# A one-layer language model on one core: another order of the first part, and the output stage inside the attention program

### What is the reference?

```python
h = (emb[x] @ W + b) * sqrt(512)                 # rows of emb are 75 wide
h = h + attention(layernorm(h))                  # qkv, rotary, causal softmax, @ W_out.T + b_out
h = h + ffn(layernorm(h))

def ffn(x):
    output = expert(x, Ws1, Wsg, Ws2)            # silu(x @ w1) * (x @ wg) @ w2
    p = softmax(x @ gate_w + gate_b)
    top = top_k(p + biases, 3)                   # weights: p of the three, made to sum to 1
    return output + sum(expert(x, W1[e], Wg[e], W2[e]) * weight[e] for e in range(7))
```

### What was edited?

In `phase_a` the order of each engine's work is another: a group's rows are split ahead of a chunk of qkv weights, embeddings come ahead of `combine` and `bias`, the qkv weights arrive in three pieces a chunk with a later start of the third chunk, and the last groups of gathers stand in another place on GpSimd. `phase_c` is gone; its steps are kinds of steps of `phase_b`'s plan. Seven of its beats (-3 to 3) are spread beside the scores of the last unit, the others come after the unit's last products. The projected tile has two accumulators in place of three, and the turned tile and the logits one each in place of two. The shared expert's weights are loaded after the last products of the attention, behind the stores of the first beats.

```diff
 phase_a, SyncE
                 for c in range(DC):
-                    if c == 1:
-                        sp.wait_ge(gathered[0], QT * 16)
-                    sp.dma_start(stage[:, c, :], t["qkv_w"][c * P:(c + 1) * P, :]).then_inc(w_in[c], 16)
+                    if c in (1, 2):
+                        sp.wait_ge(gathered[c - 1], QT * 16)
+                    for j in range(3):
+                        w = slice(j * D, (j + 1) * D)
+                        sp.dma_start(stage[:, c, w], t["qkv_w"][c * P:(c + 1) * P, w]).then_inc(w_in[c], 16)
 phase_a, GpSimd
-                for n in range(QT, 3 * QT):
+                for n in range(QT, 2 * QT + 2):
                     gather(n)
...
                 root_of(0)
-                for n in range(3 * QT, TILES):
+                for n in range(2 * QT + 2, TILES):
...
                 root_of(2)
+                root_of(GT - 1)
...
-                root_of(GT - 1)
                 pool.wait_ge(wr_ok, 8)
 phase_a, TensorE
                 combine(0)
                 turn("r", 1)
+                turn("s", 0)
                 embeds(1)
                 combine(1)
-                turn("s", 0)
                 turn("r", 2)
+                embeds(2)
+                turn("s", 1)
                 combine(2)
-                embeds(2)
+                turn("r", 3)
+                embeds(3)
                 combine(3)
                 bias()
-                turn("s", 1)
-                turn("r", 3)
-                embeds(3)
                 turn("s", 2)
                 turn("s", 3)
 phase_a, VectorE (ScalarE alike)
                 low("w", 0)
+                low("r", 0)
                 weight(0)
-                low("r", 0)
+                weight(1)
                 low("r", 1)
-                weight(1)
-                weight(2)
                 scaled(0)
                 low("s", 0)
-                low("r", 2)
-                weight(3)
-                group(2)
                 dve.wait_ge(brh_ok, 1)
...
+                weight(2)
+                low("r", 2)
+                group(2)
                 scaled(1)
                 low("s", 1)
+                weight(3)
                 low("r", 3)
+                group(3)
                 for j in range(3):
...
-                group(3)
                 scaled(2)
 phase_b, the plan
+        order = [*range(TPB), *range(TPB + SPB, TILES), *range(TPB, TPB + SPB)]
+        BEATS = 4
+        def beat(i):
+            out = [("high", i + 3), ("project", (i + 2, 0)), ("normal", i), ("project", (i + 2, 1)),
+                   ("residual", i + 1), ("project", (i + 2, 2)), ("gate", i - 1), ("project", (i + 2, 3)),
+                   ("turn", i), ("project", (i + 2, 4)), ("w_split", i)]
...
         def beside(n):
...
             if n + 1 == UNITS:
-                return sorted(out + [(0.0, ("out_load", n, 0))]
-                              + [(0.3 + 0.15 * c, ("out_w", n, c)) for c in range(DC)], key=lambda step: step[0])
+                out += [(0.0, ("out_load", n, 0))] + [(0.12 + 0.06 * c, ("out_w", n, c)) for c in range(DC)]
+                for k, i in enumerate(range(-3, BEATS)):
+                    own = beat(i)
+                    out += [(0.40 + 0.085 * (k + j / len(own)), step) for j, step in enumerate(own)]
+                return sorted(out, key=lambda step: step[0])
 attend(n), the last unit
-                out += [("norm", n, (0, r)) for r in range(RECS)]
+                out.append(("w_load", n, 0))
+                parts = [("norm", n, (0, r)) for r in range(RECS)]
+                for i in range(BEATS, TILES + 1):
+                    for step in beat(i):
+                        out += [step] + parts[:1]
+                        parts = parts[1:]
```

More of the change, by code:

```diff
@@ L154, in _ @@
                 for c in range(DC):
-                    if c == 1:
-                        sp.wait_ge(gathered[0], QT * 16)
-                    sp.dma_start(stage[:, c, :], t["qkv_w"][c * P:(c + 1) * P, :]).then_inc(w_in[c], 16)
+                    if c in (1, 2):
[3 more added lines that the diff above has]
+                        sp.dma_start(stage[:, c, w], t["qkv_w"][c * P:(c + 1) * P, w]).then_inc(w_in[c], 16)
                 const["load"](sp)
-                for g in range(1, GT):
+                for g in range(2, GT):
                     sp.wait_ge(gathered[g], QT * 16)
@@ L314, in weight @@
                 def weight(c):
-                    act.wait_ge(w_in[c], 16)
+                    act.wait_ge(w_in[c], 48)
                     act.activation(wh[:, c, :], stage[:, c, :], ACT.Copy).then_inc(wh_ok, 1)
@@ L333, in _ @@
                 high("w", 0)
+                high("r", 0)
                 weight(0)
-                high("r", 0)
                 group(0)
+                weight(1)
                 high("r", 1)
-                weight(1)
+                high("s", 0)
                 group(1)
-                weight(2)
-                high("s", 0)
-                high("r", 2)
-                weight(3)
-                group(2)
                 act.wait_ge(b_in, 16)
                 act.activation(brh, brow, ACT.Copy).then_inc(brh_ok, 1)
+                weight(2)
+                high("r", 2)
+                group(2)
                 high("s", 1)
+                weight(3)
                 high("r", 3)
+                group(3)
                 for j in range(3):
@@ L444, in _, with __init__, part, chunk @@
                 dve.wait_ge(w2_ok, 1)
-def phase_b(nc, t, keep):
+MATS = 3
+class Weights:
+    def __init__(self, nc, ctx, t, rooms):
+        self.t = t
+        self.rooms = rooms
+        self.first = None
+        self.w_held = ctx.enter_context(nc.semaphore("w_held"))
+        self.W = ctx.enter_context(nc.sbuf_tensor("W", [P, 2, MATS, 2, DC, HID], F32R))
+        self.landed = [ctx.enter_context(nc.semaphore(f"w_landed{m}")) for m in range(MATS)]
+        self.w_hi = ctx.enter_context(nc.semaphore("w_hi"))
+        self.w_lo = ctx.enter_context(nc.semaphore("w_lo"))
+    def part(self, l, m, part):
+        return self.W[:, bass.ds(l % 2, 1), m, part, :, :].rearrange("p a c n -> p (a c n)")
+    def chunk(self, l, m, part, c):
+        return self.W[:, bass.ds(l % 2, 1), m, part, c, :].rearrange("p a n -> p (a n)")
+    def stage(self, l, m):
+        if isinstance(l, int) and l == 0:
+            return self.first[m]
+        at = 0 if isinstance(l, int) and l < 3 else l % 2 * (MATS * DC * HID)
+        return self.rooms[:, bass.ds(at + m * DC * HID, DC * HID)]
+    def load(self, sp, l, expert=None):
+        early = isinstance(l, int) and l < 4
+        for m in range(MATS):
+            if not early:
+                sp.wait_ge(self.w_lo, l * MATS + (m + 1 - 2 * MATS))
+                sp.nop().then_inc(self.w_held, 1)
+            elif l in (1, 2):
+                sp.wait_ge(self.w_lo, (l - 1) * MATS + m + 1)
+            if not (early and l == 0):
+                sp.wait_ge(self.landed[m], l * 16)
+                sp.nop().then_inc(self.w_held, 1)
+            src = self.t[("ws1", "wsg", "ws2")[m]] if expert is None else \
+                self.t[("w1", "wg", "w2")[m]][bass.ds(expert, 1), :, :, :].rearrange("a p c n -> p (a c) n")
+            sp.dma_start(self.stage(l, m).rearrange("p (c n) -> p c n", c=DC), src).then_inc(self.landed[m], 16)
+    def split_high(self, act, l, m):
+        act.wait_ge(self.landed[m], l * 16 + 16)
+        act.activation(self.part(l, m, 0), self.stage(l, m), ACT.Copy).then_inc(self.w_hi, 1)
+    def split_low(self, dve, l, m):
+        dve.wait_ge(self.w_hi, l * MATS + m + 1)
+        dve.tensor_tensor(self.part(l, m, 1), self.stage(l, m), self.part(l, m, 0).bitcast(F32),
+                          ALU.subtract).then_inc(self.w_lo, 1)
+    def wait(self, pe, l, m):
+        pe.wait_ge(self.w_lo, l * MATS + m + 1)
@@ L449, in phase_b @@
+def phase_b(nc, t, keep, logits, weights):
     vo, ident, cs = keep["q"], keep["ident"], keep["cs"]
@@ L499, in phase_b @@
         owl_ok = sem("owl_ok")
+        rt, w2 = keep["rt"][0:EMBX, :, :], keep["w2"]
+        wh, wl = ([q3t[:, 0, r, c, :] for c in range(DC)] for r in range(2))
+        order = [*range(TPB), *range(TPB + SPB, TILES), *range(TPB, TPB + SPB)]
+        ah, al = (wq.rearrange("p r n -> p (r n)")[:, i * 2 * D:(i + 1) * 2 * D].rearrange("p (u d) -> p u d", u=2)
+                  for i in range(2))
+        hid, xn = (cs.rearrange("p r n -> p (r n)")[:, i * 2 * D:(i + 1) * 2 * D].rearrange("p (u d) -> p u d", u=2)
+                 for i in range(2))
+        weights.first = [keep["e_room"].rearrange("p c n -> p (c n)"),
+                         *(pair[:, i, :, :].rearrange("p h n -> p (h n)") for i in range(2))]
+        gw = sb("gw", [P, DC, EXPERTS], F32)
+        small = sb("small", [P, 2 * 6 + 2 * 2 + 2 + 1 + EXPERTS], F32)
+        stats = small[:, 0:12].rearrange("p (u k) -> p u k", u=2)
+        mv = small[:, 12:16].rearrange("p (u k) -> p u k", u=2)
```

(153 more changed lines are left out.)

143 lines of the change are left out of this document (removed).

### What does the profiler show before the change?

How to read it: one execution, slowest core, us unless ns; L and a number is a source line. 1 busy time by engine, 2 the same in 40 slices (tenths; PEclk the granted TensorE clock), 3 DMA queues, 4 the chain that set the end, 5 groups by cost and what they waited for, 6 DMA issues and landing times.

```text
span 1231.2 us, 19712 instructions
## 1 busy us (share of the span) xinstructions
PE 1160.3 (94%) x6136; PEld 824.7 (67%) x6136; DVE 604.0 (49%) x1322; ACT 531.8 (43%) x969; POOL 380.5 (31%) x376
## 2 busy tenths in 40 slices
PE   4788999999999997998999999999999999999995
PEld 3554544444445443886788888888888888888884
DVE  4475778787777773443663555222232224222221
ACT  4356677677776763333221345222332224222221
POOL 7232333333333312101057214223233223232231
PEclk9798999999999998996999999999999999999998
DMA  4021121121211211422134568422353323333332
GB/s 162 21 69 40 31 63 42 36 52 36 53 46 27 67 36 46 170 95 78 43 93 131 173 211 275 112 57 53 69 156 56 66 52 60 62 53 69 53 57 30
DMA packets 52107, 95.37 MB, mean 77 GB/s; under 512 B 10952, under 2 KB 11208, under 8 KB 51864
## 3 DMA queue, kind: packets, MB, share of 16 engines
q1 hardware_dynamic: 35544, 60.78, 15.9%
q0 software_dynamic: 14144, 28.99, 12.8%
q10 hardware_dynamic: 2304, 4.20, 1.3%
HBM read 49.62 MB, written 27.37 MB: 63 GB/s over the span
## 4 chain that ended last, share of the span: by engine, by line
PE 51%; DVE 1%; DMA 0%; ACT 0%; issue 0%; POOL 0%; ACTq 0%; POOLq 0%; DVEq 0%
PE e_ps_g L46 16%; PE e_ps_u L46 15%; PE e_ps_y L46 15%; PE e_ps_h L1617 2%; PE e_ps_x L1580 2%; DMA out<-shared,e_pairs 0%; POOL out L1541 0%; DVE e_hs L1722 0%; ACT L1276 0%; DVE r_eqt L1303 0%; DVE r_gt L1301 0%; DVE r_gts L1305 0%; DVE r_eq L1302 0%; DVE r_rank L1306 0%; DVE e_xl L1694 0%
## 5 line engine op out<-in xcount | busy, mean ns | idle before, releaser
L1541 POOL DMA_INDIRECT out<-shared,e_pairs x54 | 86.9, 1609 | 336.3 <-ACT shared L1638 295.7
L46 PE MATMUL e_ps_g<-W,e_xh 128*128 (+1 forms) x560 | 181.7, 406 | 2.3 <-DVE e_xl L1694 2.3
L46 PE MATMUL e_ps_y<-W,e_hh 128*128 (+1 forms) x560 | 178.3, 399 | 1.8 <-DVE e_hl L1730 1.8
L46 PE MATMUL e_ps_u<-W,e_xh 128*128 (+1 forms) x560 | 172.7, 390 | 0.0
L1722 DVE TENSOR_TENSOR e_hs<-e_ps_u,e_sg 128x512 f32<-128x512 f32 x70 | 48.4, 691 | 231.9 <-PE e_ps_u L46 231.7
L788 PEld LDWEIGHTS b_sc_t<-W 97*128 97x128 f32 x384 | 68.6, 190 | 136.9 <-ACT b_e L861 83.2
L788 PE MATMUL b_sc_t<-W 97*128 97x512 f32 (+3 forms) x384 | 145.5, 408 | 8.0 <-ACT b_e L861 5.2
L861 ACT ACTIVATE b_e<-b_sc_t 128x512 f32<-128x512 f32 (+3 forms) x256 | 119.5, 485 | 70.6 <-PE b_sc_t L788 67.8
L905 DVE CUSTOM_DVE_ANT_0 b_ring<-b_ring,mask_q 128x128 f32<-128x128 f32 (+3 forms) x256 | 119.0, 517 | 31.4 <-PE b_ring L768 30.3
L46 PEld LDWEIGHTS e_ps_u<-W,e_xh 128*128 128x128 f32 x560 | 105.2, 188 | 22.1 <-issue 0.3
L768 PE MATMUL b_ring<-W 96*128 96x512 f32 (+3 forms) x384 | 114.1, 354 | 1.8 <-DVE b_mx L902 0.9
(11 more groups left out here) (210 smaller groups left out, 1848.6 us busy)
## 6 DMA issues: line engine op xcount, KB each, us to landing
shared<-in_w SPq DMA_DIRECT2D x14, 1024.0 KB, 8.0
W<-W SPq DMA_DIRECT2D x128, 64.0 KB, 2.0
W<-b_lo SPq DMA_DIRECT2D x128, 64.0 KB, 2.0
shared<-in_wg SPq DMA_DIRECT2D x7, 1024.0 KB, 8.4
out<-c_h SPq DMA_DIRECT2D x16, 256.0 KB, 2.1
xn<-c_xn SPq DMA_DIRECT2D x16, 256.0 KB, 2.0
shared<-out ACTq DMA_DIRECT2D x16, 256.0 KB, 3.3
out<-shared SPq DMA_DIRECT2D x16, 256.0 KB, 3.7
```

The lines of the kernel that those rows point to most:

```text
L46: last = pe.matmul(out, l, r, start=(i == 0), stop=(i == len(terms) - 1))
L1541: pool.indirect_dma_start(out=t["out"], out_offset=bass.IndirectOffsetOnAxis(ap=pairs[:, a.at, 0:1], axis=0), in_=y[:, a.u, :], in_offset= ...
```

### How fast was the old version?

| what | value |
|---|---|
| median of three runs | 1232.34 us |
| the profiled execution: its own time, its span | 1233.17 us, 1231.2 us |
| TensorE (PE) busy | 1160.3 us, 94% of the span |
| VectorE (DVE) busy | 604.0 us, 49% |
| ScalarE (ACT) busy | 531.8 us, 43% |
| GpSimd (POOL) busy | 380.5 us, 31% |
| mean granted TensorE clock | 0.972 of full speed |

### What was expected?

TensorE was taken to bound the kernel on both sides of the handover. Handover 9.2 us, less 1.5 for new waits, plus 1 for the first part: 8.7 us gained, so 1223.6 us, between 1214 and 1233.

### Faster or slower?

Faster: a run takes 0.52% less time than it did.

The kernel takes 1223.98 us (median of 6 runs, 1221.78 to 1226.54) against 1231.13 us before (median of 6 runs; the first three of them have the median of 1232.34 us that the prediction starts from): 7.15 us less, a ratio of 0.9948 with a 95% interval of 0.9934 to 0.9962.

A forecast was written before the change was run, and what follows sets the result against it.

The forecast's parts named there:

- the main mechanism: Handover from attention to output stage: merging removes TensorE's 6.09 us of idle time and the low clock after it, 9.2 us.
- one term, that of the first part: Before the attention: rows first start the embedding about 2 us earlier, fold and bias come later; 1 us gained, no more.
- beats beside the scores only move TensorE's time: Last unit's scores: output tiles placed there add their full time to that unit and shorten the stage behind by as much.
- The sum at the handover: Between attention and output stage: 6.1 + 3.1 = 9.2 us gained, of which 1.5 us is taken back for new waits.
- The term for new waits: Merged stages: waiting output copies or roots hold up exponentials on in-order engines, expert weights queue amid row stores; 1.5 us lost.
- exponentials held up by the output stage: In-order ScalarE, VectorE and GpSimd: a waiting copy or root delays the exponentials behind it; part of the 1.5 us.
- the 14 us of such stalls: Strongest way to slower: seven beats beside the attention each stall exponentials and TensorE by 2 us, giving 1236 us; slower 0.12.
- the lead of 2 us: First part: with rows split ahead of weights, the embedding starts about 2 us earlier.
- the longer tail: First part's end: fold and bias follow the last embedding, folded weights' splits precede the scaling; still 1 us gained overall.

The follow-up runs named there:

- the merge alone: Output stage put in the attention's program, first part in its order of before, against the kernel before: 1222.12 us, ratio 0.9942.
- the first part alone: New order of `phase_a`, output stage still in its own program, against the kernel before: 1233.02 us against 1230.35 us, ratio 1.0020.
- the fifth: Against the merge alone, first group of rows split ahead of the first qkv weight chunk on ScalarE and VectorE: 1224.07 us, ratio 0.9958 to the kernel before.

### Why was the prediction right?

The prediction named 1223.6 us and a gain of 8.7 us; measured were 1223.98 us and 7.15 us. The direction, the place and the main mechanism were right; one term, that of the first part, had the wrong sign, and one piece of the gain was not in the sum.

**The main cause is the merge of the attention and the output stage into one program; the largest piece of its gain is the boundary between them.** With the merge alone the kernel takes 1222.12 us, 0.9942 of the time before (0.9923 to 0.9962), as much as the full change gains. In the traces the stretch from the last unit's first score of its first 512 rows to the experts' first product takes 137.4 us with two programs and 127.0 us with one. TensorE's products there are the same: of the 10.4 us, 4.6 are idle time and 5.7 are busy time, because the granted clock of the stretch went from 0.91 to 0.98 of full speed. In two pieces, up to the twelfth tile's projection and from there on (window, length, busy time of PE, PEld, DVE, ACT and POOL, granted clock, DMA share, GB/s), before:

```profile
441.68:537.84 96.16, 89.37 (x554) 58.23 (x553) 45.51 (x122) 41.51 (x87) 15.11 (x23) 0.95 0.25 89
537.84:579.04 41.20, 33.65 (x171) 28.70 (x169) 20.25 (x42) 15.81 (x22) 4.74 (x11) 0.81 0.23 84
```

With the full change:

```profile
440.81:530.34 89.53, 86.57 (x554) 55.28 (x553) 46.04 (x122) 43.36 (x88) 15.32 (x22) 1.00 0.27 96
530.34:567.81 37.47, 30.71 (x169) 25.15 (x167) 20.10 (x41) 15.64 (x22) 4.74 (x11) 0.92 0.25 92
```

The first piece, 6.6 us, has the boundary in it. The clock is read at the first two tiles of the output stage before the change:

```profile
485.61:492.19 6.58, 6.58 (x16) 4.89 (x17) 1.29 (x2) 1.13 (x2) 0.06 (x1) 0.51 0.70 193
492.19:495.70 3.51, 3.51 (x17) 2.83 (x16) 1.63 (x4) 1.12 (x2) 0.56 (x1) 1.00 1.05 392
```

Behind 6.09 us of idleness the first tile ran at a granted clock of 0.51, the low level of 1.2 GHz, and the next one at 1.00, which is 2.4 GHz. The Trainium skill, page "TensorE: Matmul & The Clock Gate", section "What's actually happening", says that a gate sets this clock by how busy the engine has been of late, with 1.2 GHz as the rate of an idle one; the trace agrees (0.51 behind the idle time, 1.00 a tile later).

**That beats beside the scores only move TensorE's time** held in the trace: with all of them behind the attention's last products, still in one program, the traced stretch took 127.7 us against 127.0. That kernel's median is 1225.0 us, but half of its runs lie near 1222 and half near 1229 us, and what separates the halves was not traced. The merge also has fewer accumulators, another order of tiles and later loads; no run changes these by themselves.

**The sum at the handover** was 6.1 us of idle time and 3.1 us of low clock, less 1.5 us for new waits: 7.7 us. From the last unit's first score to the twelfth tile's projection the traces differ by 6.6 us. The term for new waits was too small: of the 9.2 us, 2.5 did not come, where 1.5 were taken off. The longest is one wait of 2.2 us for a row maximum, which was 0.4 us before. In the trace three splits of the output weights, moved ahead, stand among VectorE's reductions there, which the prediction didn't name, and the wait is as long (2.17 us) with no beat beside the scores. What the prediction did name, exponentials held up by the output stage, shows as one wait of 0.55 us; the 14 us of such stalls that would have made the kernel slower did not come.

**The end of the output stage** was not in the sum. From the twelfth tile's projection to the experts' first product it took 41.2 us before and 40.7 us with the first part alone, 37.5 us with the full change, 37.4 us with the merge alone. Most of it is the clock: of the 3.7 us, 2.9 are busy time for as good as the same number of products, at a granted clock of 0.92 in place of 0.81. Why the clock fell less there, no experiment shows.

**The first part** was to gain 1 us, and it costs. The step that failed is "the last fold and the bias ... now come after it ... I count 1 us gained, no more": the lead of 2 us was right, the longer tail was mis-sized. From the end of the last embedding to the attention it is 12.3 to 12.7 us in three traces with the new order and 7.7 to 7.8 us in three with the old one, 4.9 us more with the full change than before. With the fold put back ahead of the last embedding, and the rest of the new order kept, it was 8.4 us. In the three traces with the new order the attention starts 1.4 to 2.9 us later than before. The new order alone made the kernel slower, 1233.02 us against 1230.35 (1.0020, interval 1.0007 to 1.0032).

That the time came out within 0.4 us of the forecast is in part luck. In this pair of traces the terms are 6.6 us at the handover, 3.7 us at the end of the output stage and -2.9 us in the first part, 7.4 us in all, where the sum had 7.7, nothing and 1: the piece that it didn't have made up for the term of the wrong sign. And the forecast was counted from 1232.34 us, where the median of six runs is 1231.13 us. By the medians the merge is worth 8.2 us with the old first part (1230.35 to 1222.12) and 9.0 us with the new one (1233.02 to 1223.98).

### What carries over to other kernels?

A boundary between two programs costs more than its gap: here 6.1 us of idle time were followed by 3.1 us more for one tile at the low clock, and in the traces putting both stages into one list of work took both away, whether or not their work then overlapped. When work is moved behind the last step that others wait for, count the whole chain that now stands there (product, copy, split, and what stands behind them on the in-order engines), not the product alone. And a lead won early in a stage is worth what is left of it at the stage's end.

### What was not expected of the hardware?

Executions of one kernel differ, along with TensorE's granted clock, by more than half of what this change is worth: the full change ran in 1221.78 us at a mean clock of 0.981 and in 1226.54 us at 0.975. A wait of about 2.2 us for a row maximum stands in the traces of five kernels with the merged program; behind it the granted clock stayed at 1.00 in four. In the fifth it was 0.66 from 452 to 462 us, and TensorE was busy for 89.20 us up to the twelfth tile's projection, where with the merge alone it was 86.48 us. In the first part, 12 products of an embedding took 4.73 us before the change and 5.49 us with the merge alone, from the same code, and there the profile shows a granted clock of 1.00 in both, so the cause stays open. Single traces place a cost well, but their totals can't be compared to 2 us.
